# Routing in another order, the last dense chunk in two halves, and four signs moved into the first phase

### What does this kernel compute?

```python
# x = x + gnn(layernorm(x), adj);  x = x + ffn(layernorm(x))
Wh = einsum('nf,hfd->hnd', x, W)
e = leaky_relu(e_src[:, :, None] + e_dst[:, None, :], 0.2)   # e_src, e_dst: Wh times a1, a2
att = softmax(where(adj > 0, e, NEG)); h = elu(att @ Wh)
out = relu(enc @ W1.T + b1); out = relu(out @ W2.T + b2); out = relu(out @ W3.T + b3); out = out @ W4.T + b4
...
scores = maximum(x @ gate_W + gate_b, 1e-4); p = softmax(scores); top 2 experts of each node
w = maximum(p, 0.1) of the two, divided by their sum
y = x @ expert_W[e] + expert_b[e];  out = sum over the two of w * y, divided by 2
```

### What was edited?

Three places are changed.

1. The first four signs of the first head are made by ScalarE in the first phase, behind tiles 13 and 14, from a row that one added matmul of that phase makes. The second phase starts with group 1 of head 0.
2. For the last dense chunk, means and deviations are made for two tiles and then for the other two; the first two are normed by ScalarE, with a shift that GpSimd makes, the other two by VectorE. The turned pieces lie by halves of the chunk, and the gate matmuls run once for each half.
3. Routing: the table `route_sb` is loaded in the block before. Of the 32 one-hot rows ScalarE makes ten, each by an absolute difference and a rectified line. Of the three late expert weights VectorE splits two before the first slot and the third beside it, and TensorE waits for as many as the expert of the slot needs. The scatter's targets, the shares, the weights of the two picks and the store counts are made beside slots 0 to 4.

```diff
+            SIGNS_AT = {13: (0, 1, 2), 14: (3,)}
...
+                    def first_signs(tiles):
+                        act.wait_ge(row0_s, 1)
+                        act.wait_ge(sd_out, 2)
+                        for t in tiles:
+                            act.activation(sg[:, 0, 0, t, :], p_rows[:], ACT.Sign, bias=d_bias[:, t, 0:1], saturate=False).then_inc(sign_done, 1)
...
+                        if t in SIGNS_AT:
+                            first_signs(SIGNS_AT[t])
...
+                    pe.wait_ge(sr_out, NC)
+                    pe.wait_ge(pick_s, 16)
+                    pe.matmul(p_rows[:], pick[:, 0, :], s_rows3[:, 0:CH], start=True, stop=True).then_inc(row0_s, 1)
...
-                        for g in range(NG):
+                        for g in range(n == 0, NG):
...
+                    sp.dma_start(route_sb[:, 0:P + NS + NT + 2], route).then_inc(route_in, 16)
...
+                    deviation(NC - 1, slice(0, 2))
+                    deviation(NC - 1, slice(2, TC))
...
+                    def norm_first(c):
+                        for i in range(2):
+                            act.wait_ge(shift2_s, 2)
+                            act.activation(spare(c)[:, i, :], x2[:, c * TC + i, :], ACT.Identity, bias=shift2[:, i:i + 1],
+                                           scale=rstd2[:, i:i + 1]).then_inc(xn2a_s, 1)
...
+                            norm_first(c)
                             act.wait_ge(mm_done, LAYERS * NC)
                             early_hi(4)
...
+                            sum_out(c, 0)
+                            sum_out(c, 1)
+                            mean(c, (0, 1))
+                            sum_out(c, 2)
+                            sum_out(c, 3)
+                            mean(c, (2, 3))
...
+                        for part in range(parts):
+                            here = slice(part * CH // parts, (part + 1) * CH // parts)
+                            for n, (l, r) in enumerate([(w_h, et_hi), (w_l, et_hi), (w_h, et_lo)]):
...
-                sp.dma_start(route_sb[:], route).then_inc(route_in, 16)
...
+            ACT_ROWS = tuple(range(2, 32, 3))
+            DVE_ROWS = tuple(i for i in range(2 * NT) if i not in ACT_ROWS)
...
+                    act.wait_ge(sc_step, AT_REST)
+                    for n, i in enumerate(ACT_ROWS):
+                        t = i % NT
+                        if n >= 2:
+                            act.wait_ge(act_row_s, n - 1)
+                        act.activation(away[:, n % 2, :], iota_h[:], ACT.Abs, bias=rest_f[:, i:i + 1], scale=-1.0).then_inc(away_s, 1)
+                        act.wait_ge(away_s, n + 1)
+                        act.activation(one_r[:, i, :], away[:, n % 2, :], ACT.Relu, bias=node_no[:, t:t + 1], scale=minus_no[:, t:t + 1]).then_inc(act_row_s, 1)
...
-                    for i in range(2 * NT):
+                    for i in DVE_ROWS:
...
+                    step(dve.tensor_scalar(need[:], begun, -float(EARLY), 1.0, ALU.add, ALU.max))
                     assert steps[0] == AT_SLOT
...
-                    for e in range(EARLY, E):
-                        cut_lo(e)
+                    cut_lo(EARLY)
+                    cut_lo(EARLY + 1)
...
+                    def beside(s):
+                        if s == 0:
+                            cut_lo(EARLY + 2)
+                            targets()
+                            dve.wait_ge(eb_in, 16 * E)
+                        elif s == 1:
+                            shares()
+                        elif s == 2:
+                            normal()
+                        elif s == 3:
+                            by_pick()
+                        elif s == 4:
+                            stored()
...
+                        if isinstance(s, int) and s < XR:
+                            pe.wait_ge(ewlo_s, pe.value_load(need[0:1, s:s + 1], min_val=1, max_val=E - EARLY))
+                            pe.sem_inc(carried, 1)
+                        elif isinstance(s, int) and s == XR:
+                            pe.wait_ge(ewlo_s, E - EARLY)
...
-                    pe.wait_ge(ewlo_s, E - EARLY)
-                    slot_tiles(pe, body)
+                    slot_tiles(pe, body, first=2)
```

More of the change, by code:

```diff
@@ L244, in layer_kernel @@
             p_cs = p_small
+            row0_s, sign_done = sem("row0_s"), sem("sign_done")
             id_in, w_in, a_in_s, pick_s = sem("id_in"), sem("w_in"), sem("a_in_s"), sem("pick_s")
-            x_in = [sem(f"x_in{k}") for k in range(NC)]
+            x_in = [None] + [sem(f"x_in{k}") for k in range(1, NC)]
             x0_in = [sem(f"x0_in{u}") for u in range(TC)]
-            a0_in, a0_read = [sem("a0_in0"), sem("a0_in1")], sem("a0_read")
+            adj_in_s, a0_read = [sem("adj_in_s0"), sem("adj_in_s1")], sem("a0_read")
             a0_read_pool = sem("a0_read_pool")
-            const_s, mean_s, var_s, rstd_s, neg_s, shift_s = (
-                sem("const_p"), sem("mean_p"), sem("var_p"), sem("rstd_p"), sem("neg_p"), sem("shift_p"))
+            const_s, mean_s, var_s, rstd_s, shift_s = (
+                sem("const_p"), sem("mean_p"), sem("var_p"), sem("rstd_p"), sem("shift_p"))
             stat_s, xn_s, xt_s, xhi_s, xlo_s = sem("stat_p"), sem("xn_p"), sem("xt_p"), sem("xhi_s"), sem("xlo_s")
@@ L654, in layer_kernel, with norm_piece @@
             cut_at = (("w2", "w3", "gate"), ("w4",), ("w1",))
+            def norm_piece(c, n):
+                if c < NC - 1:
+                    return (slice(None), n, slice(None)), p_t[:, n, :]
+                h, j = divmod(n, 2)
+                return (slice(None), slice(2 * j, 2 * j + 2), slice(h * CH // 2, (h + 1) * CH // 2)), p_t[:, n, :].rearrange("p (f c) -> p f c", f=2)
             def words(tile8):
@@ L752, in early_lo, with deviation @@
                         pool.tensor_tensor(ew_lo[:, e], ew_raw[:, e], ew_hi[:, e].bitcast(F32), ALU.subtract).then_inc(ewlo_a_s, 1)
-                    pool.memset(half2[:], -0.5).then_inc(half_s, 1)
-                    pool.memset(eps2[:], LN_EPS).then_inc(half_s, 1)
-                    pool.wait_ge(half_s, 2)
+                    pool.memset(half2, -0.5).then_inc(half_s, 1)
+                    pool.memset(eps2, LN_EPS).then_inc(half_s, 1)
+                    pool.memset(minus2, -1.0).then_inc(half_s, 1)
+                    pool.wait_ge(half_s, 3)
+                    def deviation(c, here):
+                        top = c * TC + here.stop
+                        pool.wait_ge(mean_s, top)
+                        pool.tensor_tensor(rstd2[:, here], mv2[:, here, 1], eps2[:, here], ALU.add).then_inc(var_s, here.stop - here.start)
+                        pool.wait_ge(var_s, top)
+                        pool.tensor_tensor(rstd2[:, here], rstd2[:, here], half2[:, here], ALU.pow).then_inc(rstd_s, here.stop - here.start)
+                        if c == NC - 1 and here.start == 0:
+                            pool.wait_ge(rstd_s, top)
+                            pool.tensor_tensor(shift2, mv2[:, here, 0], rstd2[:, here], ALU.mult).then_inc(shift2_s, 1)
+                            pool.wait_ge(shift2_s, 1)
+                            pool.tensor_tensor(shift2, shift2, minus2, ALU.mult).then_inc(shift2_s, 1)
                     for c in range(NC):
@@ L980, in hidden_lo, with sum_out, mean @@
                         dve.tensor_tensor(y_lo[:, slot, :], y_f[:, slot, :], y_hi[:, slot, :].bitcast(F32), ALU.subtract).then_inc(y_cut, 1)
+                    def sum_out(c, i):
+                        t = c * TC + i
+                        dve.wait_ge(mm_done, c * LAYERS + 6 + i)
+                        dve.tensor_tensor(x2[:, t, :], p_m[:, i, :], x2[:, t, :], ALU.add).then_inc(x2_s, 1)
+                        dve.wait_ge(x2_s, t + 1)
+                        dve.bn_stats(stats2[:, i, :], x2[:, t, :]).then_inc(stat_s, 1)
+                    def mean(c, tiles):
+                        for i in tiles:
+                            dve.wait_ge(stat_s, c * TC + i + 1)
+                            dve.bn_aggr(mv2[:, i, :], stats2[:, i, :]).then_inc(mean_s, 1)
                     def layer_out(c):
                         dve.wait_ge(xb_in[c], 16)
[L985 to L993, removed]
+                        if c < NC - 1:
+                            for i in range(TC):
+                                sum_out(c, i)
+                            mean(c, (0, 1, 2, 3))
+                        else:
+                            sum_out(c, 0)
[4 more added lines that the diff above has]
+                            mean(c, (2, 3))
                     def norm(c):
-                        dve.wait_ge(rstd_s, c + 1)
-                        for i in range(TC):
+                        for i in range(2 if c == NC - 1 else 0, TC):
+                            dve.wait_ge(rstd_s, c * TC + i + 1)
                             dve.tensor_scalar(spare(c)[:, i, :], x2[:, c * TC + i, :], mv2[:, i, 0:1], rstd2[:, i:i + 1],
@@ L1157, in turn_norm @@
```

(93 more changed lines are left out.)

71 lines of the change are left out of this document (27 added, 44 removed).

### Where does the old version spend its time?

The page is one execution under the profiler, slowest core; times in us unless marked ns, Lnnn a source line. Parts: engine busy times, 40 slices in busy tenths (PEclk is TensorE's granted clock), DMA queues, the critical chain, the costliest instruction groups (busy, mean ns, idle before and its releaser), DMA issues. The chain is left out here.

```text
span 764.2 us, 14783 instructions
## 1 busy us (share of the span) xinstructions
PE 677.5 (89%) x5681; PEld 592.6 (78%) x5682; DVE 591.4 (77%) x959; ACT 461.1 (60%) x758; POOL 217.9 (29%) x197
## 2 busy tenths in 40 slices
PE   2999957999999999999999999799974599999940
PEld 2667726999999999999999999577751388888830
DVE  5568896988889999999989998778878944444466
ACT  4654879988888898889889993545544011111100
POOL 1700000222123123223321332133331356666520
PEclk9899987999999999999999999799996599999985
DMA  8121003101101110111020004951014234445599
GB/s 304 69 83 55 1 0 98 57 30 56 57 30 57 56 57 30 57 57 38 20 67 1 2 2 166 343 213 54 20 49 159 69 124 161 165 161 162 161 377 351
DMA packets 37019, 76.75 MB, mean 100 GB/s; under 512 B 4128, under 2 KB 5408, under 8 KB 36960
## 3 DMA queue, kind: packets, MB, share of 16 engines
q1 hardware_dynamic: 30720, 55.47, 20.8%
q0 software_dynamic: 6240, 20.45, 8.2%
HBM read 57.30 MB, written 18.61 MB: 99 GB/s over the span
## 5 line engine op out<-in xcount | busy, mean ns | idle before, releaser
L829 ACT ACTIVATE sg<-p_s,d_bias 128x512 fp8e4<-128x512 f32 x512 | 299.4, 761 | 39.7 <-PE p_s L1086 39.7
L1199 PE MATMUL p_acc<-uv,sg 128*128 128x195 bf16 x2048 | 257.2, 248 | 2.9 <-DVE sg L885 2.8
L1205 PE MATMUL p_acc<-uv,m 128*128 128x195 bf16 x2048 | 257.2, 248 | 0.0
L1199 PEld LDWEIGHTS p_acc<-uv,sg 128*128 128x128 fp8e4 x2048 | 180.5, 98 | 7.9 <-DVE sg L885 3.7
L1205 PEld LDWEIGHTS p_acc<-uv,m 128*128 128x128 fp8e4 x2048 | 179.9, 97 | 0.3 <-DVE m L890 0.3
L743 POOL TENSOR_TENSOR sums<-sums,scale 128x520 f32<-128x520 f32 x32 | 45.1, 1409 | 335.6 <-DVE sums L901 335.6
L885 DVE SCALAR_TENSOR_TENSOR sg<-sg,adj 128x512 uint32<-128x512 uint32 x128 | 113.6, 888 | 7.6 <-ACT sg L829 7.5
L890 DVE TENSOR_TENSOR m<-sg,adj 128x512 uint32<-128x512 uint32 x128 | 103.2, 807 | 4.4
L1371 ACT ACTIVATE xt_hi<-p_t 128x512 fp32r<-128x512 f32 x39 | 23.3, 598 | 118.7 <-PE p_t L1518 118.7
L901 DVE TENSOR_REDUCE sums<-p_acc 128x130 f32<-128x390 f32 x128 | 69.1, 560 | 23.0 <-PE p_acc L1205 17.4
L1459 DVE TENSOR_TENSOR ring<-p_y,eb_bc 128x512 f32<-128x512 f32 x39 | 27.0, 691 | 73.6 <-issue 47.6
(11 more groups left out here) (245 smaller groups left out, 955.8 us busy)
## 6 DMA issues: line engine op xcount, KB each, us to landing
adj_in<-in_adj_t SPq DMA_DIRECT2D x32, 512.0 KB, 3.6
ew_raw<-in_expert_w SPq DMA_DIRECT2D x8, 1024.0 KB, 14.1
x<-in_x SPq DMA_DIRECT2D x4, 1024.0 KB, 7.8
xn_d<-num SPq DMA_DIRECT2D x4, 1024.0 KB, 4.8
back<-yn_d SPq DMA_DIRECT2D x4, 1024.0 KB, 11.9
back<-yn_d SPq DMA_DIRECT2D x8, 512.0 KB, 9.7
out_x<-x SPq DMA_DIRECT2D x16, 256.0 KB, 4.8
xs<-in_x SPq DMA_DIRECT2D x3, 1024.0 KB, 11.5
```

Of the source, the lines that this page charges most:

```text
L829: act.activation(sg[:, half % RH, g % GH, j, :], p_s[:, n % 2, :], ACT.Sign, bias=d_bias[:, t, h:h + 1], saturate=False).then_inc(sign_don ...
L1199: pe.matmul(p_acc[:, i, DXX // 2:DXX], sg[:, ring, g, j, here], uv[:, first + j, h, 1].rearrange("p k d -> p (k d)"), start=(first + j == ...
L1205: mm = pe.matmul(p_acc[:, i, 0:DXX // 2], m1[:, ring, g, j, here], uv[:, first + j, h, 0].rearrange("p k d -> p (k d)"), start=False, stop ...
```

### What were the times without the change?

| | before |
|---|---|
| median of 3 runs | 765.58 us (764.34 to 765.85) |
| the profiled execution's own time | 765.98 us |
| its span | 764.2 us |
| PE busy | 677.5 us (89%) |
| DVE busy | 591.4 us (77%) |
| ACT busy | 461.1 us (60%) |
| POOL busy | 217.9 us (29%) |

### Did it help?

New time over old: 0.9926, so faster.

| | before | changed |
|---|---|---|
| median of 11 runs each | 765.85 us (763.95 to 768.16) | 760.62 us (759.05 to 763.65) |
| profiled execution, its span | 764.2 us | 760.0 us |
| granted TensorE clock, mean | 0.941 | 0.939 |

The ratio of the changed kernel to the one before is 0.9926, 95% interval 0.9913 to 0.9938. It is faster, by 5.2 us, about half of the 10.3 us to which the parts of the forecast add up (the forecast itself was 9.8 us less than the 765.58 us of the first three runs).

What follows compares the result with a forecast made beforehand. It took TensorE to pace what follows three joints where no engine is full; 3.0 + 1.9 + 5.4 = 10.3 us less gave 755.3 us, forecast as 755.8 us for small losses in new waits, range 752.8 to 759.5 us.

Steps and rivals of the forecast that it cites:

- the first slots: Third joint: one weight split and the targets move behind the first slot's product, picks' arithmetic no longer delays slot 1; 4.3 us.
- the pace of the one-hot rows: Third joint, routing: VectorE's rows fall from 32 to 22, 7.23 to about 5.0 us, but TensorE's products then pace; 1.3 us.
- the last chunk: Second joint: with two tiles normed early, half of TensorE's 3.23 us of turning lies in its idle time; 1.9 us.
- the four signs: First joint, start of the second phase: signs made earlier let VectorE mask at once, first phase not longer; about 3.0 us.
- the stall by the late targets: Third joint, slots: gather 3 now waits for the late targets, which gives back 1.0 us.
- Table loaded earlier: Third joint, routing: the 1.04 us wait for the table goes, less one added step; 0.8 us.
- The fear that the lower clock would last eight more slots: Slots: clock stays at its lower level for eight more, each some 1.6 us longer, 768 us; chance of slower 0.03.

### Why the prediction gave twice the gain

The measured gain is 5.2 us (765.85 to 760.62 us); the parts of the forecast added up to 10.3 us. The kernel is faster because three joints ahead of work that TensorE paces became shorter: 2.4 us at the start of the second phase, 1.0 us in the last dense chunk, 2.05 us in the routing and first slots, 5.5 us up to the last slot in the profiles. The first loads and the final read back, which the change leaves alone, differ by 1.3 us the other way in these two profiles, so the spans differ by 4.2 us. The steps that failed are, by size: the first slots (1.7 us short, of which a gather held beside a weight split is 0.8 us and the rest is only in part traced), the pace of the one-hot rows (1.3 us), the last chunk (0.9 us), the four signs (0.6 us) and the stall by the late targets (0.3 us).

- **Four signs made early, forecast 3.0 us.** The mechanism was right. The first mask product came 3.02 us sooner and the gap in the first phase took the three signs without lengthening it; with this part of the change alone the kernel took 762.48 us against 766.07 before. The size was off by 0.6 us. The forecast took it from the start of TensorE's first product; but ScalarE's signs pace the masks of head 0 (VectorE idles for them, 0.90 us, ahead of each group of masks before and 0.89 us in the changed kernel behind its second), and four signs fewer are 4 x 0.58 = 2.3 us. So VectorE comes to the sums of head 0 only 2.34 us sooner, and TensorE, started 3.0 us sooner, waits 0.8 us for them at 132 us. From the first head to the 32nd the lead stays at 2.34 us, so the claim that a stretch paced by TensorE passes a lead on holds there.
- **Last chunk in two halves, forecast 1.9 us.** The forecast was that half of the chunk's turning would move into idle time of TensorE. The scores of the last chunk did arrive 1.95 us sooner than in the kernel before with only the early signs added (copied out 457.28 against 459.23 us after the second phase's first matmul). What failed is the silent step that VectorE would be free to use them. The first operation of the choice of experts now began inside GpSimd's weight split (4.59 us), lasted until the split's end and took 1.85 us; before, the two overlapped by 0.3 us. With the split taken off GpSimd and a plain copy by ScalarE in its place (which gives other values), the operation took 0.17 us and 1.03 us came back: 2.0 us in all, near the forecast. The `et_lo` operations, one of whose inputs lies in PSUM, took 2.48 us beside the split and 2.49 us without it, so not every operation is held; nor is every one that only reads SBUF, as a BATCH_NORM_STATS2 of 128x512 elements took 0.69 us inside an earlier such split of GpSimd and 0.69 us outside of one. The Trainium skill, GPSIMD Engine Reference, section Key points, says that GpSimd shares its SBUF interfaces with VectorE and contends with VectorE's operations that run in a two-port mode or have two SBUF inputs. The trace agrees as far as it goes: none of the operations that weren't held has two inputs in SBUF. The held one has a single input there too, so by that sentence it ran in a two-port mode, and which mode an operation ran in, no run here shows.
- **Table loaded earlier, forecast 0.8 us.** Right: from the routing's first operation to the remainders from which the rows are made (`rest_f`) 4.93 us against 5.73.
- **Ten of 32 one-hot rows moved from VectorE to ScalarE, forecast 1.3 us, "but TensorE's own products then pace".** This step failed; it gave 0.0 us: from `rest_f` over the 32 rows and their products to the node numbers (`ids`) it takes 9.29 us before and after. The 0.22 us between the products of one row and of the next, before, was VectorE's pace (7.23 us for 32 rows), which made the rows one at a time, and not TensorE's; given rows, TensorE issues its products 0.04 us apart. The pace was then ScalarE's, 0.82 us for each of ten rows, a cost that the forecast did not count. With seven rows on ScalarE the same stretch took 7.72 us.
- **First slots, with one of three weight splits and the targets moved behind the first slot and the picks' arithmetic away from the second, forecast 4.3 us.** Measured from `ids` to the second slot's products 2.6 us (16.41 to 13.81). The forecast silently had the second slot's gather (gather 1) land as before. Beside VectorE's weight split its issue took 2.01 us instead of 0.96, and the first slot, whose products stand behind the turning of the second slot's rows, waited for it; with the targets made ahead of all weight splits it began before them, took 0.95 us, and the slot came 0.8 us sooner. TensorE also idles 0.82 us ahead of its first product, marked as issue, where it was 0.19 us. The added register reads of the change lie there, but no run took them out, so that part stays argued; with the targets ahead, TensorE waited there 0.90 us for VectorE instead.
- **Stall of 1.0 us, as gather 3 waits for the late targets.** Right in kind, 1.34 us (a lead of 6.03 us at the second slot's products, 4.69 at the third's). Moved only ahead of the third weight split, the targets gave back 0.4 us, as gather 3 then ran beside that split for 2.88 us; ahead of all splits they brought the second slot 0.48 us and the third 1.83 us forward, so the stall between the two is gone; 1.33 us of this reached the last slot.

With seven rows on ScalarE instead of ten, the targets ahead of all splits, and GpSimd's split left out, all three together, the kernel took 756.86 us, 9.4 us below the 766.27 us measured beside it. Up to the last slot that is 3.4 us less in the profiles, of the 4.8 us that are missing there (10.3 less 5.5): most of what is missing lies in these three places. The fear that the lower clock would last eight more slots did not come true: by 606 us a product took 0.39 us again, as before from 612 us. Its price of 1.6 us a slot was too low: in the kernel before, products came 0.43 us apart at the lower clock and 0.23 us at the higher, which is 2.4 us for the twelve of a slot.

### What carries over to other kernels?

A pace that is read off an engine while another feeds it is the feeder's: before it is used as a floor, look for a stretch in which the inputs were all there. An earlier start is worth what the pacing engine is spared, here 2.3 us of signs, and not the 3.0 us by which its follower starts sooner. When work is moved to an idle engine, price it there in full (here two operations and a wait, 0.82 us, against one of 0.23 us) and split by those prices. And when a change shifts an operation of GpSimd or a gather in time, look what VectorE does in that window; a 32-element operation can cost as much as what is left of GpSimd's 4.6 us one.

### What was not expected of the hardware?

- A VectorE operation on 128x32 elements lasted 1.85 us beside a GpSimd operation with two inputs and ended 0.03 us after it; 0.17 us without it.
- The issue of a gather on GpSimd took 0.94 to 0.98 us alone (the first 1.29 us) and 1.5 to 2.9 us when it began well inside one of VectorE's splits of 128x2048 weights (two inputs each). In seven such cases (two each in the kernel before, the changed one and the one with the targets ahead of all splits, one with the targets only ahead of the third) it ended 0.82 or 0.83 us after the split in which it had begun. Issued 0.3 us ahead of the splits it took 0.95 us, and so did one issued 0.01 us after a split's start (601.27 and 601.26 us, with the targets ahead of all splits).
- ScalarE's operations on 128x128 elements of 16 bits took 0.39 and 0.49 us, and in a chain of two with a wait between them 0.82 us a pair, against 0.23 us for VectorE's one operation.
